# Two-layer graph attention on eight cores: who places the masks, adds and normalises around the last head group

## The diff under test

Around the last group the work is dealt out anew:

- VectorE places the masks of seven more tiles (46, 47, 50, 51, 52, 54, 56), which TensorE placed before.
- The copy of the third group's values out of PSUM moves from ScalarE to VectorE; the fourth group's is not copied at all: VectorE multiplies it out of PSUM by the inverted sums, one half of the columns after the other (`finish_last_group`).
- The first group is normalised by VectorE in place of GpSimd; GpSimd does all adds of the third group before it subtracts c of graph 0. A product with the row flag for graph 0 moves to VectorE.
- On TensorE the row sums of the third group come before tile 54 (they came after tile 57), the transposes of graph 0's result after tiles 58 and 59 (they came after tiles 60 and 61), and the last gate products go by halves of the columns and then by groups.
- VectorE's list around this is written in a new order.

```diff
@@ -54,7 +54,8 @@
 
 PLACED_IN_GROUP = (0, 1, 5, 9, 13)
 PLACED = tuple(S_TILES * group + i for group in range(1, GROUPS * B) for i in PLACED_IN_GROUP)
-PLACED_BY_DVE = (20, 26, 30, 31, 36, 42)
+PLACED_BY_DVE = (20, 26, 30, 31, 36, 42, 46, 47, 50, 51, 52, 54, 56)
+LAST = GROUPS * B - 1
 WARM_UP = (10, 9)
 PIECES = 6
 TERMS = 3
@@ -178,7 +179,7 @@
 
         s_j, max_i, neg_z, neg_max0 = (per_node(name) for name in ("s_j", "max_i", "neg_z", "neg_max0"))
         sum0, rsum0, var0, rstd0 = (per_node(name) for name in ("sum0", "rsum0", "var0", "rstd0"))
-        var1, rstd1, rstd1f = (per_node(name) for name in ("var1", "rstd1", "rstd1f"))
+        var1, rstd1 = (per_node(name) for name in ("var1", "rstd1"))
         minus_mean, shift1, mean_flagged = (per_node(name) for name in ("minus_mean", "shift1", "mean_flagged"))
         nonempty, inv_nonempty, row_flag = (per_node(name) for name in ("nonempty", "inv_nonempty", "row_flag"))
         stats0, stats1 = sb("stats0", [P, B, NT, 6]), sb("stats1", [P, B, NT, 6])
@@ -265,6 +266,7 @@
         probs_added = sem("probs_added")
         probs_added_dve = sem("probs_added_dve")
         av_copied = sem("av_copied")
+        av_copied_dve = sem("av_copied_dve")
         sums_ready = sem("sums_ready")
         sums_turned = sem("sums_turned")
         sums_inverted = sem("sums_inverted")
@@ -281,10 +283,10 @@
         mv1_ready = sem("mv1_ready")
         var1_ready = sem("var1_ready")
         rstd1_ready = sem("rstd1_ready")
-        rstd1f_ready = sem("rstd1f_ready")
         minus_mean_ready = sem("minus_mean_ready")
         mean_flagged_ready = sem("mean_flagged_ready")
         shift1_ready = sem("shift1_ready")
+        shift1_ready_0 = sem("shift1_ready_0")
         out_ready = [[sem(f"out_ready_{n}_{j}") for j in range(2)] for n in range(B)]
         out_stored = sem("out_stored")
 
@@ -534,7 +536,9 @@
                 pe.wait_ge(probs_ready, S_TILES * (GROUPS * n + g) + exps_of(kt))
                 if kt == 0 and g == 0:
                     pe.wait_ge(v_copied, 2 * n + 2)
-                if kt == 0 and u:
+                if kt == 0 and GROUPS * n + g == LAST:
+                    pe.wait_ge(av_copied_dve, 1)
+                elif kt == 0 and u:
                     pe.wait_ge(av_copied, GROUPS * n + g)
                 if u == 0:
                     pe.wait_ge(max_lo_made, 2)
@@ -769,6 +773,7 @@
             for i in range(4):
                 st_tile(1, 1, i + 2)
                 gate_c(0, 1, i // CT, i % CT)
+            row_sums(1, 0)
             for i in range(6, 8):
                 st_tile(1, 1, i)
                 gate_x(1, 0, i % CT)
@@ -776,21 +781,19 @@
             for i in range(8, 10):
                 st_tile(1, 1, i)
                 gate_x(1, 1, i % CT)
-            row_sums(1, 0)
             for i in range(10, 12):
                 st_tile(1, 1, i)
+                turn_result(0, i % CT)
             attend_values(1, 1, 1)
             for i in range(12, S_TILES):
                 st_tile(1, 1, i)
-                if i < 14:
-                    turn_result(0, i % CT)
                 if i == 14:
                     attend_values(1, 1, 2)
             row_sums(1, 1)
             attend_values(1, 1, NT - 1)
             pe.wait_ge(quarter_made, 1)
-            for g in range(GROUPS):
-                for half in range(2):
+            for half in range(2):
+                for g in range(GROUPS):
                     for ft in range(CT):
                         gate_c(1, g, half, ft)
             turn_x1_of_result(1)
@@ -890,11 +893,10 @@
                                    bias=half_bg[:, ft:ft + 1], scale=0.5).then_inc(tanh_ready, 1)
 
             def normalise_tiles(n, half, tiles):
-                act.wait_ge(shift1_ready, 2 * n + half + 1)
+                act.wait_ge(shift1_ready if n else shift1_ready_0, half + 1)
                 for tt in tiles:
                     last = act.activation(out_sb[:, n, tt, :], result_ps(n, tt), ACT.Identity,
-                                          bias=shift1[:, n, tt:tt + 1],
-                                          scale=(rstd1 if n else rstd1f)[:, n, tt:tt + 1])
+                                          bias=shift1[:, n, tt:tt + 1], scale=rstd1[:, n, tt:tt + 1])
                 last.then_inc(out_ready[n][half], 1)
 
             act.wait_ge(w0_loaded, LDMA)
@@ -946,14 +948,11 @@
                 exp_tiles(n, g, 9, 5)
                 copy_max_hi(part + 1)
                 exp_tiles(n, g, 14, 2)
-            exp_tiles(1, 1, 0)
-            copy_group(1, 0)
-            exp_tiles(1, 1, 4, 2)
+            exp_tiles(1, 1, 0, 6)
             act.wait_ge(bg_halved, 1)
             tanh_gate(0, 0)
             tanh_gate(0, 1)
             exp_tiles(1, 1, 6, 10)
-            copy_group(1, 1)
             for half in range(2):
                 normalise_tiles(0, half, (2 * half, 2 * half + 1))
             tanh_gate(1, 0)
@@ -1098,10 +1097,32 @@
                     dve.wait_ge(c_ready, 2)
                 dve.transpose(rec[:], rec_by_node[:, :, None].broadcast_to([P, N // DK, DK])).then_inc(rec_ready, 1)
 
+            def copy_third_group():
+                dve.wait_ge(av_done, NT * LAST)
+                dve.tensor_copy(cT[1][:, 0, :], av_ps[:]).then_inc(av_copied_dve, 1)
+
+            def finish_last_group():
+                turn_sums(1, 1)
+                dve.wait_ge(sums_turned, LAST + 1)
+                dve.reciprocal(rec_by_node[:], sums_by_node[:].rearrange("p (b c) -> p b c", c=DK)[:, :, 0]
+                               ).then_inc(sums_inverted, 1)
+                dve.wait_ge(sums_inverted, LAST + 1)
+                blocks = N // DK // 2
+                for half in range(2):
+                    cols, here = slice(half * HN, half * HN + HN), slice(half * blocks, half * blocks + blocks)
+                    dve.transpose(rec[:, cols], rec_by_node[:, here, None].broadcast_to([P, blocks, DK])
+                                  ).then_inc(rec_ready, 1)
+                    dve.wait_ge(rec_ready, LAST + half + 1)
+                    dve.wait_ge(av_done, NT * (LAST + 1))
+                    dve.tensor_tensor(cT[1][:, 1, cols], av_ps[:, cols], rec[:, cols], ALU.mult).then_inc(c_ready, 1)
+
             def normalise_group(n, g, half):
                 cols = slice(half * HN, half * HN + HN)
                 dve.wait_ge(rec_ready, GROUPS * n + g + 1)
-                dve.wait_ge(av_copied, GROUPS * n + g + 1)
+                if n:
+                    dve.wait_ge(av_copied_dve, 1)
+                else:
+                    dve.wait_ge(av_copied, g + 1)
                 dve.tensor_tensor(cT[n][:, g, cols], cT[n][:, g, cols], rec[:, cols], ALU.mult).then_inc(c_ready, 1)
 
             def add_third_to_first(n, g):
@@ -1143,13 +1164,18 @@
                     last = dve.bn_aggr(mv1[:, n, tt, :], stats1[:, n, tt, :])
                 last.then_inc(mv1_ready, 1)
 
-            def flag_mean(half):
+            def flag_mean(n, half):
 
                 tiles = slice(2 * half, 2 * half + 2)
-                dve.wait_ge(mv1_ready, 2 + half + 1)
+                dve.wait_ge(mv1_ready, 2 * n + half + 1)
                 dve.wait_ge(row_flag_ready, 2)
-                dve.tensor_tensor(mean_flagged[:, 1, tiles], mv1[:, 1, tiles, 0], row_flag[:, 1, tiles], ALU.mult
-                                  ).then_inc(mean_flagged_ready, 1)
+                if n:
+                    dve.tensor_tensor(mean_flagged[:, 1, tiles], mv1[:, 1, tiles, 0], row_flag[:, 1, tiles], ALU.mult
+                                      ).then_inc(mean_flagged_ready, 1)
+                else:
+                    dve.scalar_tensor_tensor(out=minus_mean[:, 0, tiles], in0=mv1[:, 0, tiles, 0], scalar=-1.0,
+                                             in1=row_flag[:, 0, tiles], op0=ALU.mult, op1=ALU.mult
+                                             ).then_inc(minus_mean_ready, 1)
 
             def normalise_half(half):
 
@@ -1251,28 +1277,39 @@
             place_mask(42)
             max_tiles(1, 1, 9, 5)
             split_maxima(6)
+            normalise_group(0, 0, 0)
             max_tiles(1, 1, 14, 2)
             turn_sums(0, 1)
             split_maxima(7)
+            normalise_group(0, 0, 1)
+            place_mask(46)
+            place_mask(47)
             turn_inverted(0, 1)
             for half in range(2):
                 normalise_group(0, 1, half)
+            dve.wait_ge(bg_loaded, LDMA)
+            dve.tensor_scalar(half_bg[:], half_bg[:], 0.5, None, ALU.mult).then_inc(bg_halved, 1)
+            place_mask(50)
+            place_mask(51)
+            copy_third_group()
+            place_mask(52)
+            finish_group(1, 0)
+            place_mask(54)
+            mix(0, 0)
+            place_mask(56)
+            mix(0, 1)
             flag_rows(0)
             flag_rows(1)
-            dve.wait_ge(bg_loaded, LDMA)
```

(38 more changed lines are left out.)

## What the kernel has to compute

```python
# x: (16, 512, 256) f32, adj: (16, 512, 512) 0/1
def layer0(h, W, a, adj):                       # one head, softmax over axis 1
    Wh = h @ W
    e = leaky((Wh @ a1)[:, :, None] + (Wh @ a2)[:, None, :])
    attention = softmax(where(adj > 0, e, -9e15), axis=1)
    return leaky(attention @ Wh)

def layer1(x, adj, Wq, Wk, Wv, Wg, bg):         # 8 heads of 32
    q, k, v = heads(x @ Wq.T), heads(x @ Wk.T), heads(x @ Wv.T)
    scores = where(adj != 0, q @ k.T / sqrt(32), -inf)
    c = merge(softmax(scores) @ v)
    gate = sigmoid(concat([c, x]) @ Wg.T + bg)
    return gate * x + (1 - gate) * c

x = layernorm(x + layer0(x, W, a, adj))
x = layernorm(x + layer1(x, adj, Wq, Wk, Wv, Wg, bg))
```

## The kernel as it stood

| | us |
|---|---|
| median of 3 runs | 153.92 (152.26 to 154.04) |
| profiled execution | 153.72 |
| its span on the slowest core | 151.9 (all cores 148.2 to 151.9) |
| TensorE busy | 141.9 (93%) |
| VectorE busy | 114.2 (75%) |
| GpSimd busy | 87.5 (58%) |
| ScalarE busy | 81.3 (53%) |
| share of TensorE in the chain that ended last | 77% |

### One profiled run, no edit

The page is one execution under the profiler, slowest core; times in us unless marked ns, Lnnn a source line. Parts: engine busy times, 40 slices in busy tenths (PEclk is TensorE's granted clock), DMA queues, the critical chain, the costliest instruction groups (busy, mean ns, idle before and its releaser), DMA issues.

```text
span 151.9 us, 2382 instructions; the slowest of 8 cores (148.2 to 151.9 us)
## 1 busy us (share of the span) xinstructions
PE 141.9 (93%) x769; PEld 95.1 (63%) x769; DVE 114.2 (75%) x302; ACT 81.3 (53%) x159; POOL 87.5 (58%) x98
## 2 busy tenths in 40 slices
PE   7999999999999999998999999989999999999840
PEld 7798998988768778673423543344465666354730
DVE  0185868778988999989626999599859709598591
ACT  3123779430635326556666973975736397554811
POOL 3301478014145950000799999999999943987430
PEclk9999999999999999999999999999999999999997
DMA  3799999600047996049405860000000000000404
GB/s 77 165 334 309 323 310 282 223 5 0 0 106 163 209 209 150 1 101 209 113 1 145 201 144 6 2 0 0 1 1 6 0 0 0 0 6 0 138 0 138
DMA packets 10050, 15.49 MB, mean 102 GB/s; under 512 B 1333, under 2 KB 3637, under 8 KB 10038
## 3 DMA queue, kind: packets, MB, share of 16 engines
q1 hardware_dynamic: 10038, 15.34, 38.0%
HBM read 7.87 MB, written 1.05 MB: 59 GB/s over the span
## 4 chain that ended last, share of the span: by engine, by line
PE 77%; DVE 9%; ACT 6%; SPq 3%; DMA 2%; issue 1%; POOLq 0%; POOL 0%; DVEq 0%; ACTq 0%
PE s_ps L487 10%; PE av_ps L543 9%; PE st_ps L524 6%; PE st_ps L626 6%; PE st_ps L515 4%; PE s_ps L439 4%; DVE s_ps L1061 4%; PE misc_ps L552 3%; PE work_ps L449 3%; SPq L318 3%; PE s_ps L586 2%; PE misc_ps L439 2%; PE s_ps L419 2%; PE work_ps L396 2%; PE st_ps L396 2%; PE work_ps L467 2%
## 5 line engine op out<-in xcount | busy, mean ns | idle before, releaser
L1327 POOL TENSOR_TENSOR probs<-probs 128x512 f32<-128x512 f32 x40 | 50.3, 1288 | 23.2 <-PE av_ps L543 22.3
L1061 DVE CUSTOM_DVE_ANT_0 s_ps<-s_ps,mask_q 128x512 f32<-128x512 f32 x64 | 44.1, 702 | 6.6 <-PE s_ps L487 6.3
L875 ACT ACTIVATE probs<-st_ps 128x512 f32<-128x512 f32 x50 | 28.7, 600 | 21.8 <-PE st_ps L524 14.7
L487 PE MATMUL s_ps<-k_stack,q_stack 96*128 96x512 f32 x64 | 27.2, 430 | 1.6 <-DVE row_max L1061 1.1
L524 PE MATMUL st_ps<-q_stack,k_stack 98*128 98x512 f32 x50 | 26.0, 534 | 0.1
L487 PEld LDWEIGHTS s_ps<-k_stack,q_stack 96*128 96x128 f32 x64 | 11.9, 188 | 15.5 <-DVE row_max L1061 10.3
L543 PE MATMUL av_ps<-probs,v 128*32 128x512 f32 x128 | 17.1, 604 | 0.0
L515 PE MATMUL st_ps<-mask_k,ident_bf 128*128 128x512 bf16 x33 | 12.8, 388 | 0.5 <-ACT xs L841 0.3
L524 PEld LDWEIGHTS st_ps<-q_stack,k_stack 98*128 98x128 f32 x50 | 9.7, 195 | 4.1 <-ACT st_ps L861 1.7
L626 PE MATMUL st_ps<-ones_row 128*128 128x128 f32 x38 | 8.8, 429 | 1.1 <-DVE minus_half L1165 1.1
L515 PEld LDWEIGHTS st_ps<-mask_k,ident_bf 128*128 128x128 bf16 x33 | 3.2, 97 | 10.5 <-ACT probs L875 6.5
(11 more groups left out here) (217 smaller groups left out, 309.6 us busy)
## 6 DMA issues: line engine op xcount, KB each, us to landing
q_stack<-q_parts SPq DMA_DIRECT2D x24, 128.0 KB, 2.4
k_stack<-xs SPq DMA_DIRECT2D x24, 128.0 KB, 2.5
probs<-in_adjT SPq DMA_DIRECT2D x2, 1024.0 KB, 12.3
adj_in<-in_adj SPq DMA_DIRECT2D x2, 1024.0 KB, 14.4
att<-in_xT SPq DMA_DIRECT2D x2, 512.0 KB, 8.7
y<-in_x SPq DMA_DIRECT2D x2, 512.0 KB, 14.6
out_x<-out_sb SPq DMA_DIRECT2D x4, 256.0 KB, 2.2
w_in<-in_w SPq DMA_DIRECT2D x1, 256.0 KB, 3.4
```

Of the source, the lines that this page charges most:

```text
L487: pe.matmul(s_ps[:, tile % 2, :], q_stack[0:96, n, s, qt * P:(qt + 1) * P], k_stack[0:96, n, s, :], start=True, stop=True).then_inc(s_read ...
L875: act.activation(probs[:, buffer_of(n, g, kt), h4, :], st_ps_of(tile), ACT.Exp, scale=SCALE).then_inc(probs_ready, 1)
L1061: dve.tensor_tensor_reduce(s_ps[:, tile % 2, :], s_ps[:, tile % 2, :], mask_q[:, n, i % NT, :], 1.0, 2 * MASKED, ALU.add, ALU.max, row_max ...
L1327: last = pool.tensor_tensor(probs[:, first, h4], probs[:, first, h4], probs[:, other, h4], ALU.add)
```

## Measured

The kernel now needs 5.2% more time.

The changed kernel takes 161.17 us (median, 161.04 to 162.6) against 153.82 us before: 7.35 us more. The ratio is 1.0517, with a 95% interval of 1.048 to 1.0553, so it is slower beyond doubt.

What follows compares the result with a forecast made beforehand. The prediction took TensorE to bound the kernel from 104 to 143 us where the change acts. Added waits of 1.9 + 3.3 + 1.0 less 2.3 us saved gave 3.9 us on 153.9; it forecast 157.6 us, range 155.3 to 159.8.

Steps and rivals of the forecast that it cites:

- Tile 46 must wait for its mask, 1.9 us: Scores of tile 46: VectorE's mask lets them start at about 115.4, TensorE being ready near 113.5; 1.9 us added.
- Tile 54 must wait for the whole of finishing the third group, 3.3 us: Tile 54, just after the third group's sums: VectorE masks only after finishing that group, 2.6 us plus 0.7; 3.3 us added.
- The last sums wait about 1 us for GpSimd's and VectorE's adds: Before the last sums: the add chain of 8.5 us, just covered before, now makes them wait about 1 us.
- 2.3 us are taken off: Savings on TensorE and in the tail: seven masks 1.5 us, ScalarE's copy wait 0.3, tail by halves 0.5.
- The short wait for ScalarE's copy, 0.3 us: On TensorE's path: a short wait for ScalarE's copy is taken off, saving 0.3 us.
- the 0.5 predicted: Tail: first half of the gate ready 0.9 us earlier, second half not, so 0.5 us saved.
- The sum, 3.9 us: Whole kernel: three added waits, 1.9 + 3.3 + 1.0, less 2.3 saved, give 3.9 us on 153.9.
- The strongest rival in the prediction: At tiles 46 and 54: VectorE gets ahead, both mask waits under 1 us, end near 152.5 us; no separate chance given.

## Review

### Why the prediction had the direction and missed the size

The main cause of the 7.35 us: TensorE, which bounds this stretch, was made to wait for VectorE, and pays for it twice, in the wait and in the products behind it at half clock. With the waits kept at their length and filled with idle products, the granted clock stayed at 1.00 on all cores of the profiled execution, and 3.5 us of the loss vanished (ratio to before 1.0288 in place of 1.0517); what is left, 4.4 us, is what the waits cost as time, less what the change saves.

By step of the prediction:

- *Tile 46 must wait for its mask, 1.9 us.* Right: 1.67 to 1.73 us on all cores. What it costs is more: giving that mask and the next back to TensorE brought 2.8 us in the changed kernel, and 2.7 and 3.1 us in two other settings, where the wait less the two masks is 1.3 us. In the last of these, cores that had the wait and kept their clock took 1.6 us more than cores without it (29.4 us after 27.8), and cores whose clock also fell once another 1.6 us (31.0).
- *Tile 54 must wait for the whole of finishing the third group, 3.3 us.* Right: 3.27 us on all cores, and for the reason given. But behind it stood a second wait that the prediction did not see. With the mask placed ahead of the finishing in VectorE's list, the kernel got 1.6 us slower: the transposes of graph 0's result, put forward too, then waited 2.0 and 2.5 us for the mixing, which ran beside GpSimd's adds at up to 1.5 us an instruction. In a kernel with that edit and the first two masks back at TensorE, putting the sums and transposes back in their old places, with VectorE's list to match, took off 5.7 us.
- *The last sums wait about 1 us for GpSimd's and VectorE's adds.* 0.5 to 0.7 us, on four of the eight cores for ScalarE's last exponentials and not for the adds, plus 0.5 us for ScalarE just ahead. Left out were 0.4 us for the mask of tile 52 and 0.4 us for VectorE's first product out of PSUM in the midst of the last gate products.
- *2.3 us are taken off.* Seven masks of 0.21 us are 1.5 us. The short wait for ScalarE's copy, 0.3 us, is gone, but the one for the mask of tile 52 has its place. The tail from the first of the last gate products to the end went from 12.6 us (139.29 to 151.9) to 12.2 us (147.26 to 159.5), 0.4 us for the 0.5 predicted.
- *The sum, 3.9 us* (153.9 and 3.9 are 157.8, not the 157.7 written). This is the step that failed. From the turning of the last maxima to the first of the last gate products the kernel before took 26.0 us (113.28 to 139.29). With the idle products in the waits it takes 31.4 us (111.84 to 143.28 on core 3): 5.4 us more, less 0.4 us in the tail, 5.0 us. That is the sum that was meant, about 1 us too small. (The span grew by 3.6 us only, 151.9 to 155.5, since the slowest core before came to this stretch at 113.28 us, 1.4 us later than this one.) The changed kernel itself takes 33.0 us there on core 0 (110.23 to 143.19) and 35.7 us on core 7 (111.60 to 147.26). The further 1.5 us (one fall to 0.50) to 4.2 us (two falls, the second of them longer) are the clock, and the prediction had no term for it at all: it priced a wait as the time for which TensorE stands still, and all later work at the length it has in the trace of before.

The Trainium skill, "TensorE: Matmul & The Clock Gate", Part 1, says of this gate that "the default state is throttled, and activity releases the throttle", with 1.2 and 2.4 GHz as the two states. By that the trace agrees: from 110 to 144 us 0.50 and 1.00 are the two levels, the falls come behind waits, and in the profile with the waits filled with products that nobody uses none comes.

The strongest rival in the prediction, that VectorE gets ahead and the mask waits shrink under 1 us so that the kernel ends near 152.5 us, did not happen: the waits were 1.7 and 3.3 us. Where both were taken away and TensorE's list was kept, the transposes waited instead and the kernel still took 160.3 us.

How the loss divides, by ratios (7.9 us in all, where the medians give 7.35): the masks of tiles 46 and 47 on VectorE 2.8 us; sums and transposes put forward on TensorE, with VectorE's list to match, 4.1 us (from 1.0336 with those two masks back to 1.0071 with the lists back too); the rest 1.1 us (1.0071), a wait of 2.1 us for the last add against what five masks and the halves save. Each of the first two contains its share of the clock. The filling run has the widest interval (1.021 to 1.0366, from two executions), and a third execution, of 162.27 us and left out of it, would bring the clock's 3.5 us down to 2.1. So this size is loose. That there is such a part does not hang on that run: within one profile, with the same waits on every core, the cores with one fall took 33.0 us for the stretch and those with two 35.7, and in the setting with the tile 46 wait and no other mask wait over 0.4 us it was 29.4 without a fall and 31.0 with one. Not tried: the change with VectorE's list sped up enough to serve TensorE's new one, or with the mixing kept clear of GpSimd's adds.

### What to carry to other kernels

Where an engine is busy throughout, an instruction moved forward in its list is only as early as what it waits for: go through the other engine's list, in order, up to each new wait, and add the times there, for all of the moved instructions and not just the first. A wait put on a TensorE that had none is to be priced with the products behind it at half clock, and on eight cores with the worst of them. A cheap test for the second half is to fill the wait with products into a free bank.

### What the runs showed of the hardware

- The granted clock fell to 0.50 behind waits of 1.7 us on some cores (2, 4 and 7 in the changed kernel's profile) and stayed at 1.00 behind the wait of 3.27 us on another (core 4). The same program with the same waits had core spans of 154.5 to 159.5 us. With the two earlier masks back at TensorE, all eight cores had the wait of 3.27 us; seven fell to 0.50 behind it, and core 7 stayed at 1.00.
- Beside GpSimd's adds some of VectorE's instructions on SBUF slow, above all those with two operands there, and statistics read from PSUM do not. In the changed kernel's profile (core 7), with GpSimd adding from 135.65 to 140.66 us:

```profile
138.68 0.76 DVE L1160 BATCH_NORM_STATS2 stats<-work_ps 128x6 f32<-128x256 f32 x2 [4.53 <-PE work_ps L605]
...
139.76 0.93 DVE L1176 SCALAR_TENSOR_TENSOR minus_mean<-mv,row_flag 128x2 f32<-128x2 f32 x1
```

```profile
135.65 5.01 POOL L1364 TENSOR_TENSOR probs<-probs 128x512 f32<-128x512 f32 x4 [11.99 <-PE av_ps L547]
```

  Statistics of 256 elements from PSUM take their usual 0.4 us each, a product of two elements from SBUF 0.93 us (0.16 us elsewhere); it ends at 140.69 us, where the last of GpSimd's four adds ends. In another order of VectorE's list the mixing took 1.4 to 1.5 us in place of 0.42, and a comparison of four elements with one operand 1.24 in place of 0.16. Reciprocals of the same size stayed at 0.18 us. The Trainium skill, "SBUF — State Buffer", section "SBUF: two separate sides", tells of a port pair that VectorE and GpSimd share as "an exclusive lock, not a bandwidth split". The trace agrees: however small the slowed instructions are, they take about what is left of one of GpSimd's adds (1.3 us), 0.9 to 1.5 us.
